# Reordering the last attention steps and the reductions and roundings around the up projection

## The diff under test

In the last attention steps TensorE transposes a normalised batch after the step's output product instead of before the projection, and ScalarE copies it out after the step's own rounding. VectorE's normalisation of a batch moves from the end of the even step into the next odd step, behind that step's maxima and lower part; the two reductions for a batch's extremes are separated from it and placed by a table, EXT_AT. The last up tile is computed and evacuated in two halves of 256 tokens. ScalarE rounds all 11 gate tiles ahead of the up tiles, and the first up tile in two halves; VectorE makes all elementwise products first and then takes the minima over four, four and three tiles at once, instead of after each product. The roundings ahead of the down products come in another order, and 10 dummy matmuls stand there instead of 16.

```diff
@@ -48,9 +48,10 @@
 LATE = STEPS - Q_AHEAD
 CAP = QMAX + 0.5 - 2.0 ** -6
 SIG_TOP = 11.090339630053647
-P_FIRST = 8
+LOWEST = ((0, 4), (4, 8), (8, FT))
 OQ_PIECES = [(0, 0, 2), (0, 2, 5), (0, 5, FT)] + [(b, *span) for b in range(1, B) for span in ((0, 5), (5, FT))]
 X2_AT = {60: (0, 1), 61: (2, 3), 62: (4, 5), 63: (6,)}
+EXT_AT = {51: 0, 53: 1, 55: 2, 57: 3, 61: 4, 62: 5, 63: 6}
 EARLY = 4
 SLOT_OF = (5, 9, 13, 25)
 WO_AT = (1, 2, 3, 4, 5, 6, 13, 14)
@@ -483,8 +484,6 @@
                 f = t + Q_AHEAD
                 if t + AHEAD < STEPS:
                     scores(t + AHEAD)
-                for b in X2_AT.get(t, ()):
-                    transpose_x2(b)
                 if t >= 1:
                     project(t - 1)
                 if f < STEPS:
@@ -492,6 +491,8 @@
                 head_out(t)
                 if f < STEPS:
                     q_second(f)
+                for b in X2_AT.get(t, ()):
+                    transpose_x2(b)
             project(STEPS - 1)
             keep_warm(12)
             transpose_x2(B - 1)
@@ -542,12 +543,22 @@
                     pe.wait_ge(g_free, 2 * FT + 3)
                 if n >= 8:
                     pe.wait_ge(u_free, n - 7)
+                if n < 2 * FT - 1:
+                    for c in range(HC):
+                        mm = ffn_part(1, n // FT, n % FT, c, UP_BANK(n))
+                    mm.then_inc(u_mm, 1)
+            for half in range(2):
+                pe.wait_ge(u_free, 2 * FT + half - 8)
                 for c in range(HC):
-                    mm = ffn_part(1, n // FT, n % FT, c, UP_BANK(n))
+                    for n, (i, j) in enumerate(((0, 0), (0, 1), (1, 0))):
+                        mm = nc.tensor.matmul(banks[UP_BANK(2 * FT - 1 + half)][:, 0:256],
+                                              wgu[:, 2 * FT - 1, i, c * P:(c + 1) * P],
+                                              xq[:, j, c, 512 + half * 256:768 + half * 256],
+                                              start=c == 0 and n == 0, stop=c == HC - 1 and n == 2)
                 mm.then_inc(u_mm, 1)
-            pe.wait_ge(u_free, 2 * FT)
+            pe.wait_ge(u_free, 2 * FT + 1)
             pe.wait_ge(worst_out, 5)
-            keep_warm(16)
+            keep_warm(10)
 
             pe.wait_ge(wd_loaded, 16 * FT)
             for b in range(B):
@@ -674,14 +685,14 @@
                     wo_upper(n)
                 if t + AHEAD < STEPS:
                     exps(t + AHEAD)
-                for b in X2_AT.get(t, ()):
-                    copy_x2(b)
                 act.wait_ge(pv_mm, t + 1)
                 if t >= 1:
                     act.wait_ge(wo_mm, t)
                 hi(o_s[:, 0, :], banks[OB][:, :], HEAD_OUT).then_inc(o_hi, 1)
                 if f < STEPS:
                     q_upper(f)
+                for b in X2_AT.get(t, ()):
+                    copy_x2(b)
             copy_x2(B - 1)
 
             def rounded(dst, src, q):
@@ -729,13 +740,13 @@
                 rounded(gate_i[:, t, :], gate[:, t, :], QP).then_inc(p_round, 1)
 
             act.wait_ge(q_inv, 3)
-            for t in range(P_FIRST):
+            for t in range(FT):
                 p_rounded(t)
             act.wait_ge(q_inv, 4)
-            for t in range(FT):
+            rounded(up_i[:, 0, 0:512], up[:, 0, 0:512], QU).then_inc(u_round, 1)
+            rounded(up_i[:, 0, 512:TOK], up[:, 0, 512:TOK], QU).then_inc(u_round, 1)
+            for t in range(1, FT):
                 rounded(up_i[:, t, :], up[:, t, :], QU).then_inc(u_round, 1)
-                if t + P_FIRST < FT:
-                    p_rounded(t + P_FIRST)
 
             def oq_half(i):
                 b, first, end = OQ_PIECES[i]
@@ -745,7 +756,9 @@
             act.wait_ge(q_inv, 5)
             for i, (b, first, end) in enumerate(OQ_PIECES):
                 rounded(up_i[:, first:end, b * P:(b + 1) * P], up[:, first:end, b * P:(b + 1) * P], QO).then_inc(oq_round, 1)
-                if i >= 1:
+                if i < 3:
+                    oq_half(i)
+                elif i >= 4:
                     oq_half(i - 1)
             oq_half(len(OQ_PIECES) - 1)
 
@@ -858,15 +871,14 @@
                 nc.vector.bn_aggr(mv[:, b, :], bn[:, b, :]).then_inc(ln2_mv, 1)
                 dve.wait_ge(ln2_mv, b + 1)
                 nc.vector.tensor_scalar(veps[:, b:b + 1], mv[:, b, 1:2], 1e-5, None, ALU.add).then_inc(ln2_var, 1)
-                if b == B - 1:
-                    y_extremes(b)
 
             def ln2_apply(b):
                 dve.wait_ge(ln2_rstd, b + 1)
                 nc.vector.tensor_scalar(xln2[:, b, :], y[:, b, :], mv[:, b, 0:1], rstd[:, b:b + 1], ALU.subtract, ALU.mult).then_inc(ln2_out, 1)
-                if b < B - 1:
-                    y_extremes(b)
-
+
+            def ln2_extremes(b):
+                y_extremes(b)
+                dve.wait_ge(ln2_rstd, b + 1)
                 dve.wait_ge(y_ext_out, b + 1)
                 nc.vector.tensor_scalar(stats[:, QX, :, b], y_ext[:, b, :], mv[:, b, 0:1], rstd[:, b:b + 1],
                                         ALU.subtract, ALU.mult).then_inc(x2_stat, 1)
@@ -943,6 +955,8 @@
                     maxima(t + AHEAD)
                 if t + 1 < STEPS:
                     p_lower(t + 1)
+                if final and t % QUADS >= 3 and t % 2 == 1:
+                    ln2_apply(t % QUADS // 2 - 1)
                 for v in units_at(t, 0):
                     unit_scales(v)
                 for v in units_at(t, 1):
@@ -963,11 +977,12 @@
                 lo(o_s[:, 1, :], banks[OB][:, :], o_s[:, 0, :], HEAD_OUT).then_inc(o_lo, 1)
                 if f < STEPS:
                     q_lower(f)
-                if final and t % QUADS >= 2 and t % 2 == 0:
-                    ln2_apply(t % QUADS // 2 - 1)
+                if t in EXT_AT:
+                    ln2_extremes(EXT_AT[t])
             nc.vector.memset(ones, 1.0).then_inc(ones_set, 1)
             add_y(STEPS - 1)
             ln2_stats(B - 1)
+            ln2_extremes(B - 1)
             ln2_apply(B - 1)
 
 
@@ -1020,6 +1035,15 @@
                 dve.wait_ge(xq_hi, i + 1)
                 lo(xq[:, 1, c, cols], x2t_i[:, c, cols], xq[:, 0, c, cols], 0.5).then_inc(xq_lo, 1)
             floor_of(QG, qc[:, QX, 9:10])
+
+            def evacuate_half(half):
+
+                n = 2 * FT - 1
+                part = banks[UP_BANK(n + half)][:, 0:256]
+                dve.wait_ge(u_mm, n + half + 1)
+                nc.vector.tensor_scalar(up[:, FT - 1, 512 + half * 256:768 + half * 256], part, 1.0, None,
+                                        ALU.mult, ALU.max, accum_out=stats[:, QU, 0, n + half:n + half + 1])
+                nc.vector.tensor_reduce(stats[:, QU, 1, n + half:n + half + 1], part, AX.X, ALU.min, negate=True).then_inc(u_free, 1)
 
             def evacuate(dst, q, n, bank, mm_sem, free_sem):
 
@@ -1072,9 +1096,11 @@
             dve.wait_ge(worst_red, 2)
             quantiser(QP, qc[:, QP, 1:2], -1.0)
             scale_of(QP, qc[:, QG, 10:11])
-            for n in range(FT + 1, 2 * FT):
+            for n in range(FT + 1, 2 * FT - 1):
                 evacuate(up, QU, n, UP_BANK(n), u_mm, u_free)
-            dve.wait_ge(u_free, 2 * FT)
+            evacuate_half(0)
+            evacuate_half(1)
+            dve.wait_ge(u_free, 2 * FT + 1)
             worst_of(QU, 2 * FT)
             dve.wait_ge(worst_red, 3)
             quantiser(QU, qc[:, QG, 1:2])
@@ -1082,19 +1108,20 @@
             chain(nc.vector.tensor_tensor(qc[:, QU, 10:11], qc[:, QU, 3:4], qc[:, QP, 3:4], ALU.mult))
             floor_of(QO, qc[:, QU, 10:11])
 
-            def product(t):
-                dve.wait_ge(u_round, t + 1)
-                dve.wait_ge(p_round, t + 1)
-                nc.vector.tensor_tensor_reduce(up[:, t, :], up_i[:, t, :], gate_i[:, t, :], 1.0, 0.0, ALU.mult, ALU.max,
-                                               stats[:, QO, 0, t:t + 1]).then_inc(o_prod, 1)
-
-            product(0)
-            for t in range(FT):
-                if t + 1 < FT:
-                    product(t + 1)
-                dve.wait_ge(o_prod, t + 1)
-                nc.vector.tensor_reduce(stats[:, QO, 1, t:t + 1], up[:, t, :], AX.X, ALU.min, negate=True).then_inc(o_stat, 1)
-            dve.wait_ge(o_stat, FT)
+            def product(t, first, end, col, rounds):
+                dve.wait_ge(u_round, rounds)
+                return nc.vector.tensor_tensor_reduce(up[:, t, first:end], up_i[:, t, first:end], gate_i[:, t, first:end], 1.0, 0.0,
+                                                      ALU.mult, ALU.max, stats[:, QO, 0, col:col + 1])
+
+            dve.wait_ge(p_round, FT)
+            product(0, 0, 512, FT, 1)
+            product(0, 512, TOK, 0, 2).then_inc(o_prod, 1)
+            for t in range(1, FT):
+                product(t, 0, TOK, t, t + 2).then_inc(o_prod, 1)
+            for k, (first, end) in enumerate(LOWEST):
+                dve.wait_ge(o_prod, end)
```

(2 more changed lines are left out.)

## The program it belongs to

```python
def act_qdq(x, bits=16):
    qmax = 2 ** bits - 1
    mn = jnp.minimum(jnp.min(x), 0.0)
    mx = jnp.maximum(jnp.max(x), 0.0)
    scale = jnp.maximum((mx - mn) / qmax, 1e-12)
    zp = jnp.clip(jnp.round(-mn / scale), 0, qmax)
    q = jnp.clip(jnp.round(x / scale) + zp, 0, qmax)
    return _ste(x, (q - zp) * scale)
...
    xq = act_qdq(x)
    up = act_qdq(jnp.einsum('bsh,ih->bsi', xq, wu))
    gate = act_qdq(jnp.einsum('bsh,ih->bsi', xq, wg))
    sig = fixed_qdq(jax.nn.sigmoid(gate), sigmoid_scale)
    gate = act_qdq(gate * sig)
    o = act_qdq(gate * up)
    return jnp.einsum('bsi,hi->bsh', o, wd)
...
x = x + attention(layernorm(x), ctx, Wq, Wk, Wv, Wo)
x = x + ffn(layernorm(x), w_gate, w_up, w_down)
```

## Where the time went without the edit

| | |
|---|---|
| median of 3 runs | 834.17 us (833.83 to 835.82) |
| profiled execution, own time | 835.34 us |
| its span in the trace | 833.5 us, mean granted clock 0.977 |
| TensorE matmul busy | 782.4 us, 94% |
| VectorE busy | 601.2 us, 72% |
| ScalarE busy | 436.1 us, 52% |
| GpSimd busy | 231.0 us, 28% |
| last attention projection ends, gate products start | 610.7 us, 620.8 us |
| last up product ends | 736.6 us |
| elementwise products with extremes end, down products start | 767.8 us, 773.6 us |
| TensorE from 690 to 700 us | 10.00 us busy, 48 matmuls, granted clock 1.00 |
| TensorE from 750 to 760 us | no matmul, granted clock 0.50 |

### Its profile

One profiled execution on the slowest core, in us unless ns is written; L12 is line 12 of the kernel. 1 busy time (PEld: TensorE's weight loads), 2 busy tenths in 40 slices (PEclk: granted clock), 3 DMA queues, 4 the chain that ended last, 5 costly groups with the idle time before them and its releaser, 6 DMA issues.

```text
span 833.5 us, 12648 instructions
## 1 busy us (share of the span) xinstructions
PE 782.4 (94%) x4782; PEld 469.3 (56%) x4782; DVE 601.2 (72%) x1111; ACT 436.1 (52%) x946; POOL 231.0 (28%) x366
## 2 busy tenths in 40 slices
PE   8999999999999999999999999998779999931998
PEld 3456576666666666666666666664434444410445
DVE  5876557788777788777788778998646559979431
ACT  6255446656656656656656655545541029763910
POOL 0210313456434456434456434433200000000000
PEclk9999999999999999999999999999999999975999
DMA  9224046756456656466756447987561000000011
GB/s 317 74 78 126 21 92 142 166 130 149 102 118 149 164 130 150 101 117 149 165 130 149 102 92 163 171 157 146 108 116 23 1 0 1 1 1 0 26 39 39
DMA packets 203581, 85.51 MB, mean 103 GB/s; under 512 B 170368, under 2 KB 187008, under 8 KB 203520
## 3 DMA queue, kind: packets, MB, share of 16 engines
q1 hardware_dynamic: 203520, 84.69, 44.3%
HBM read 31.72 MB, written 10.75 MB: 51 GB/s over the span
## 4 chain that ended last, share of the span: by engine, by line
PE 79%; DVE 9%; POOL 3%; DMA 3%; issue 2%; ACT 2%; SPq 1%; ACTq 0%; POOLq 0%; DVEq 0%
PE bank L326 23%; PE bank L510 14%; PE bank L444 12%; PE bank L428 9%; PE bank L416 8%; PE bank L563 7%; PE bank L448 6%; POOL arena L1129 2%; DMA arena<-in_x 2%; DVE arena L757 2%; DVE arena L1088 1%; DMA arena<-in_w_units 1%; ACT arena L613 1%; DVE nraw L812 1%; ACT arena L689 1%
## 5 line engine op out<-in xcount | busy, mean ns | idle before, releaser
L326 PE MATMUL bank<-arena 128*128 128x256 f16 (+1 forms) x1872 | 260.6, 292 | 1.9 <-DVE arena L757 1.9
L326 PEld LDWEIGHTS bank<-arena 128*128 128x128 f16 x1872 | 183.0, 98 | 83.3 <-DVE arena L757 3.4
L1129 POOL TENSOR_SCALAR arena<-arena,rsum 128x256 f32<-128x256 f32 x256 | 134.2, 524 | 304.9 <-DVE rsum L823 290.8
L757 DVE SCALAR_TENSOR_TENSOR arena<-bank,arena 128x512 f16<-128x512 f32 x168 | 114.7, 689 | 112.4 <-ACT arena L571 111.9
L757 DVE SCALAR_TENSOR_TENSOR arena<-arena 128x512 f16<-128x512 f32 (+5 forms) x196 | 170.7, 885 | 25.8 <-ACT arena L571 25.3
L571 ACT ACTIVATE arena<-bank 128x512 f16<-128x512 f32 x168 | 98.7, 598 | 165.1 <-PE bank L428 94.1
L571 ACT ACTIVATE arena<-arena 128x512 f16<-128x512 f32 (+6 forms) x172 | 135.3, 809 | 44.8 <-POOL arena L1129 19.4
L613 ACT ACTIVATE arena<-bank,nmax 128x256 f32<-128x256 f32 x256 | 117.8, 472 | 56.6 <-DVE nmax L815 55.1
L444 PE MATMUL bank<-arena 128*128 128x512 f16 x512 | 122.5, 382 | 1.8 <-ACT arena L571 1.8
L510 PE MATMUL bank<-arena 128*128 128x512 f16 x528 | 115.8, 383 | 2.1 <-DVE arena L757 2.1
L428 PE MATMUL bank<-arena 128*128 128x512 f16 x384 | 93.3, 379 | 2.6 <-DMA arena<-arena 2.6
(11 more groups left out here) (93 smaller groups left out, 487.0 us busy)
## 6 DMA issues: line engine op xcount, KB each, us to landing
arena<-in_w_units SPq DMA_DIRECT2D x33, 256.0 KB, 3.6
w_ready<-arena SPq DMA_DIRECT2D x33, 256.0 KB, 3.3
arena<-in_wq SPq DMA_DIRECT2D x32, 256.0 KB, 3.6
arena<-in_wo SPq DMA_DIRECT2D x32, 256.0 KB, 3.6
arena<-in_x SPq DMA_DIRECT2D x1, 2048.0 KB, 15.0
out<-arena SPq DMA_DIRECT2D x7, 256.0 KB, 2.0
arena<-in_wk SPq DMA_DIRECT2D x4, 256.0 KB, 4.8
arena<-in_ctx_t SPq DMA_DIRECT2D x4, 256.0 KB, 5.1
```

Of the source, the lines that this page charges most:

```text
L326: last = nc.tensor.matmul(bank, a(i, c), b(j, c), start=start and c == 0 and n == 0, stop=stop and c == chunks - 1 and n == 2)
L757: return nc.vector.scalar_tensor_tensor(out=dst, in0=src, scalar=scale, in1=part, op0=ALU.mult, op1=ALU.subtract)
L1129: done = nc.gpsimd.tensor_scalar(p_s[:, t % 2, :, hh, :], p_s[:, t % 2, :, hh, :], rsum[:, t % 2, hh:hh + 1], P_SCALE, ALU.mult, ALU.mult)
```

## Timing with the edit

New time over old: 0.9902, so faster.

The changed kernel took 825.75 us (median of 4 runs, 825.49 to 828.12) against 834.14 us before: the ratio is 0.9902, with a 95% interval of 0.9890 to 0.9914, or 8.4 us less. In the two profiled executions the span went from 833.5 to 823.9 us, 9.6 us less. The profiled execution of the kernel before (835.34 us) lay 1.2 us above its median, that of the changed kernel (825.74) at its median, so 1.2 of the 9.6 us come from which executions were profiled.

The account below looks back on a forecast made before the run. Bounds: VectorE's list and TensorE behind its transposes in the last attention steps, VectorE behind the up products, dummy matmuls ahead of the down products. Sum: 6.5 + 0.4 + 1.8 + 1.3 = 10.0 us, so 824.2 us, range 820.5 to 828.0.

Parts of the forecast that it names:

- three waits: Last attention steps: 3.0 us for ScalarE's copies, 1.9 for a normalisation and 1.7 of slow projection matmuls all go, 6.6 us.
- the 3.0 us idle and the lower clock behind it: Last attention steps: transposes wait 3.00 us for ScalarE's copies, then eight projection matmuls take 3.38 us instead of 1.7; both go.
- the 1.87 us wait: Last attention steps: a round of transposes holds the projections back 1.87 us for a normalisation; this goes.
- the 6.5 us forecast for the attention stage: Attention's term in the sum: of 6.6 us, about 6 to 7 were expected to reach the gate products.
- the extremes: Last attention step: normalisation and extremes of a batch stand ahead of the maxima, from 588.08 to 590.05 us.
- The last batch: End of attention: the last batch's normalisation now stands behind its extremes and costs some 0.3 us back.
- Half a tile at the end: End of the up products: last evacuation and reduction become half, about 0.6 us, less 0.2 for shorter matmuls: 0.4 us.
- The elementwise products: Behind the up products: the 0.94 us rounding wait, most of the one ahead of the first product, some reduction overhead: 1.8 us.
- Ten dummies in place of sixteen: Ahead of the down products: sixteen dummies take 5.70 us; ten should end about 1.3 us earlier, with the first pieces ready.
- way to no gain: Last projection ends as late as now, and down products run several us at the lower clock: 835 us; slower 0.03.

## Looking back

### Why the prediction was right in its range, and where its steps failed

**The main cause.** The kernel is faster mainly because the last five attention steps lost their two hold-ups: VectorE no longer normalises a batch, waiting for GpSimd's root, ahead of the last maxima, and TensorE no longer stands behind transposes that wait for a copy or a normalisation. In the traces the gate products start 7.0 us earlier (620.84 to 613.82 us) out of 9.6 us of the span; the time fell from 834.14 to 825.75 us, 8.4 us, where 10.0 were forecast. With both attention parts put back and the rest kept, the gate products start at 620.89 us again and the kernel took 831.38 us, 3.7 below the 835.09 of the kernel before beside it: that much came there from the changes behind the gate products, and 6.0 more from the attention part. In a second comparison the attention part brought 3.7 us and the rest 2.75, so it is the larger share in both, though in the second by less than its runs spread (828.41 to 831.10 with the attention part alone).

**Both parts are needed.** The forecast added up three waits as if each went by itself. With VectorE's old order put back alone the start of the gate products fell back by 4.95 us; with the old place of the transposes alone, by 4.00 us. Counted from the kernel with both put back, one part brings 2.1 us, the other 3.1, and both together 7.1. The traces show why. VectorE's new order alone brings the output product of step 62 forward by 7.1 us (599.36 to 592.27), but it makes the next normalisation too late for transposes in the old place: TensorE waits 3.93 us for it, and the eight projection matmuls behind take 3.10 us in place of 1.89. The new place of the transposes alone leaves the maxima late: TensorE waits 2.03 us for a rounding that comes after them, and the eight matmuls behind take 2.93 us.

**Step that held in size: the 3.0 us idle and the lower clock behind it.** From the output product of step 61 to that of step 62 the change gained 4.95 us; 3.0 of idle and 1.7 of slow matmuls had been forecast. The last maxima now start 0.04 us behind their scores, where they had started 3.7 us behind. The forecast gave this wait to TensorE's order, with VectorE's beside it; it went with VectorE's new order alone, with the transposes and copies still in their old place.

**Step that failed: the 1.87 us wait.** The forecast booked as gained the wait of the last transposes for a normalisation. TensorE no longer waits for that, but for the transfer of the last transposed probabilities, 2.03 us; from step 62 to 63 the kernel lost 0.6 us. The chain that sets this is maxima, exponentials, normalisation of the probabilities, rounding and lower part, 8.27 us from the start of the last maxima (584.19) to the start of the transfer (592.46), and then 5.85 us of transfer. The forecast had no term for that chain.

**Term that was not in the sum: 2.4 us from step 59 to 60.** VectorE's old order held the steps ahead of the last ones as well: two waits of 0.47 and 0.69 us are gone there. About 0.9 us of the 2.4 is only the eight transposes, which now stand behind the output product of step 60: with their old place put back alone this stretch took 6.08 us without a wait, against 5.21 in the changed kernel. This omission, with 0.7 us more that are gained by step 59, and that of the transfer nearly cancel, so that the 6.5 us forecast for the attention stage lie near the 7.0 that came by luck and not by the reasoning.

**Step that failed in part: the extremes.** They were named together with the normalisation as what holds the maxima up. With only the extremes put back ahead of the maxima the kernel took 825.37 us, 9.7 us below the 835.09 of the kernel before beside it, and the gate products started only 0.39 us later: reductions that need nothing from GpSimd fill the wait for the root. In the kernel before, where they stand behind the normalisation, they still delay the maxima by 1.4 us (588.63 to 590.05). That leaves the normalisation with its wait (0.94 us before, 1.32 us in the kernel with VectorE's old order) as the hold-up on VectorE's side that the runs point to; it was not put back by itself.

**The last batch.** The extremes ahead of its normalisation were forecast to cost 0.3 us and cost 0.4 (7.41 us are gained where the last projection is added to the residual, 7.02 at the gate products).

**Up and products.** Half a tile at the end: 0.4 us forecast, 0.5 found (117.18 to 116.68 us from the first gate product to the combined extremes). The elementwise products: 1.8 forecast, 1.33 found (29.76 to 28.43 us from there to their combined extremes). The term was mis-sized in the waits. The wait of 0.94 us for a gate rounding went, but 0.39 us for an up rounding came in its place, and the first product starts 0.98 us behind the first rounding instead of 1.37, so only 0.4 of the 0.70 us of idle ahead of it went.

**Down products.** Ten dummies in place of sixteen: 1.3 us forecast, 1.32 found (5.86 to 4.54 us from the combined extremes to the first down product). But 0.5 us of it was given back: the first real matmuls ran at the lower clock, and the 297 down products took 57.72 us instead of 57.23. The forecast had the lower clock there only in its way to no gain.

**What stays open.** The traces show 9.6 us and the medians 8.4; the profiled execution of the kernel before lay 1.2 us above its median. A second comparison of the same two kernels gave 6.5 (827.41 against 833.90), and both lie below the 10.0 that were forecast. The attention part alone is worth 3.7 us by the times of the second comparison, and 6.0 in the first (831.38 us with both attention parts put back, 825.37 with only the places of the extremes put back), where the traces have 7.0. In the trace of the attention part alone 1.7 us are lost to the lower clock behind a wait of 1.97 us that the changed kernel also has (1.91 us, without a loss in its traced execution). That such stretches make up the differences between traces and medians is argued, not shown.

### What to carry to other kernels

In a list of work that runs in order, look for the instruction that waits for another engine and stands ahead of the one that starts the next long chain; moving that one counts, and independent work left in the same place can cost almost nothing, because it fills the wait (here 0.4 us). When two hold-ups stand in series, price them together: here removing either alone left an idle stretch (2.03 or 3.93 us) and slower matmuls behind it, and one of the two waits was new, because one engine's new order did not fit the other's old one. And before a wait is booked as gained, work out when the next thing that TensorE needs will be there, here the transfer of the probabilities.

### What the runs showed of the hardware that was not expected

The granted clock does not come and go at the same place in executions of the same work. Ahead of the down products, with TensorE idle for about 30 us before, the weight loads went from one per 0.43 us (granted clock 0.50) to the faster pace at 772.32 in the kernel before, 4.2 us after the first dummy; in the changed kernel after 5.1 us (764.33 against 759.26), in its second traced execution after 5.9 (765.51 against 759.58), and with the extremes put back after about 2.5 (762.16 against 759.65). The gate stage of the kernel before had a granted clock of 0.86 from 620 to 632 us, and the kernel with both attention parts put back, which starts that stage at the same time and after the same idle stretch of 2.08 us, had 1.00.

A wait of about 2 us can be enough for the lower clock, and need not be. Matmuls were slow behind an idle stretch of 1.97 us with the attention part alone (18 in 4.3 us instead of 2.6, granted clock 0.60) and of 2.03 us with VectorE's old order (eight in 2.93 instead of 1.89). They were not slow behind 2.03 us in the changed kernel, 2.18 us in its second traced execution, and 2.07 us further on in the kernel with the attention part alone.
